# The output projection of a wide attention phase in one piece instead of four quarters

### What does this kernel compute?

```python
def _attn(xq, xc, Wq, Wk, Wv, Wo, bo):
    ...
    q = (xq @ Wq).reshape(B, N, HEADS, D_HEAD)
    k = (xc @ Wk).reshape(B, S, HEADS, D_HEAD)
    v = (xc @ Wv).reshape(B, S, HEADS, D_HEAD)
    scale = D_HEAD ** (-0.5)
    scores = jnp.einsum('bnhd,bshd->bhns', q, k) * scale
    attn = jax.nn.softmax(scores, axis=-1)
    out = jnp.einsum('bhns,bshd->bnhd', attn, v).reshape(B, N, HEADS * D_HEAD)
    return out @ Wo + bo
...
x = _attn(_ln(x, g1, b1), _ln(x, g1, b1), Wq1, Wk1, Wv1, Wo1, bo1) + x
x = _attn(_ln(x, g2, b2), context, Wq2, Wk2, Wv2, Wo2, bo2) + x
x = _geglu_ff(_ln(x, g3, b3), Wp, bp, Wf, bf) + x
```

### What was edited?

```diff
-Y_PARTS = 4
+Y_PARTS = 1
```

### What does the profiler show before the change?

The page is one execution under the profiler, slowest core; times in us unless marked ns, Lnnn a source line. Parts: engine busy times, 40 slices in busy tenths (PEclk is TensorE's granted clock), DMA queues, the critical chain, the costliest instruction groups (busy, mean ns, idle before and its releaser), DMA issues.

```text
span 2295.1 us, 42332 instructions
## 1 busy us (share of the span) xinstructions
PE 2106.7 (92%) x15696; PEld 1529.7 (67%) x15696; DVE 1451.3 (63%) x3359; ACT 1317.4 (57%) x3499; POOL 646.3 (28%) x684
## 2 busy tenths in 40 slices
PE   0899999999988999999989999999999899999997
PEld 0667776676666777766667777766766577777665
DVE  4677676564556776665656776664555476766664
ACT  3555566543466655665666556644445665565565
POOL 0444443100003444430023444330000144443200
PEclk9999999995799999999989999997888999999999
DMA  9201001000000010010000010010000000000000
GB/s 336 94 5 48 19 19 33 10 2 1 1 1 1 1 52 11 20 33 10 7 8 6 15 47 1 19 43 1 1 1 1 1 1 15 11 1 1 1 1 10
DMA packets 14265, 51.03 MB, mean 22 GB/s; under 512 B 1800, under 2 KB 5584, under 8 KB 10896
## 3 DMA queue, kind: packets, MB, share of 16 engines
q1 hardware_dynamic: 14064, 48.33, 6.1%
HBM read 35.74 MB, written 12.58 MB: 21 GB/s over the span
## 4 chain that ended last, share of the span: by engine, by line
PE 75%; DVE 11%; ACT 8%; issue 4%; DMA 2%; SPq 0%; POOL 0%; ACTq 0%; DVEq 0%; POOLq 0%
PE ps_s L814 11%; PE ps_w L891 9%; PE ps_o L910 9%; PE ps_x L712 5%; PE ps_x L639 5%; PE ps_s L872 5%; PE ps_o L930 4%; PE ps_w L834 4%; PE ps_x L641 3%; PE ps_x L640 3%; PE ps_x L755 3%; PE ps_s L853 3%; PE ps_w L639 2%; PE ps_w L640 2%; PE ps_w L641 2%
## 5 line engine op out<-in xcount | busy, mean ns | idle before, releaser
L1277 POOL TENSOR_TENSOR pr<-pr,rden 128x512 f32<-128x512 f32 x512 | 529.5, 1051 | 774.7 <-DVE rden L1237 774.7
L1019 ACT ACTIVATE pr<-ps_s,negmax 128x256 f32<-128x256 f32 x1024 | 476.3, 471 | 457.4 <-DVE negmax L1213 446.7
L1241 DVE COPY pt<-ps_w 128x512 f32<-128x512 f32 x512 | 350.7, 685 | 170.5 <-PE ps_w L891 167.1
L1213 DVE TENSOR_REDUCE negmax<-ps_s 128x2 f32<-128x512 f32 x512 | 350.2, 684 | 122.7 <-PE ps_s L814 122.1
L891 PE MATMUL ps_w<-ident,pr 128*128 128x128 f32 x2048 | 318.4, 278 | 44.5 <-DVE pt L1241 40.4
L814 PE MATMUL ps_s<-qk 64*128 64x256 f32 x2048 | 295.5, 407 | 28.6 <-ACT qk L1050 26.1
L891 PEld LDWEIGHTS ps_w<-ident,pr 128*128 128x128 f32 x2048 | 236.0, 142 | 119.9 <-issue 64.4
L1030 ACT ACTIVATE pr<-ps_s 128x512 f32<-128x512 f32 (+1 forms) x384 | 194.9, 561 | 165.1 <-PE ps_s L872 164.5
L910 PE MATMUL ps_o<-pt,v 128*64 128x256 f32 x2048 | 277.7, 392 | 0.0
L1298 POOL TENSOR_TENSOR rstd<-ve,cols 128x2 f32<-128x2 f32 x80 | 55.8, 698 | 708.3 <-DVE ve L1115 707.9
L814 PEld LDWEIGHTS ps_s<-qk 64*128 64x128 f32 x2048 | 180.8, 188 | 83.8 <-issue 52.2
(11 more groups left out here) (162 smaller groups left out, 3619.4 us busy)
## 6 DMA issues: line engine op xcount, KB each, us to landing
qk_ring<-qk_scratch SPq DMA_DIRECT2D x9, 1024.0 KB, 5.3
qk_scratch<-qk_ring SPq DMA_DIRECT2D x6, 1024.0 KB, 11.2
wo_ring<-in_wo SPq DMA_DIRECT2D x8, 512.0 KB, 3.4
wv_ring<-wv_scratch SPq DMA_DIRECT2D x4, 768.0 KB, 5.1
wv_ring<-wv_scratch SPq DMA_DIRECT2D x3, 1024.0 KB, 4.8
qk_ring<-qk_scratch SPq DMA_DIRECT2D x3, 768.0 KB, 8.0
v<-in_wq SPq DMA_DIRECT2D x3, 512.0 KB, 8.2
qk_scratch<-qk_ring SPq DMA_DIRECT2D x2, 768.0 KB, 17.1
```

Of the source, the lines that this page charges most:

```text
L1019: last = act.activation(weights(u, ab)[:, t, :], scores_bank(u, ab)[:, t, :], ACT.Exp, bias=negmax[:, u % SM_N, ab, t:t + 1], accum_out=de ...
L1213: dve.tensor_reduce(negmax[:, u % SM_N, ab, :], scores_bank(u, ab)[:, :, :], AX.X, ALU.max, negate=True).then_inc(max_ready.sem, 1)
L1241: dve.tensor_copy(turned(u, ab)[:, :], ps_t).then_inc(pt_ready.sem, 1)
L1277: pool.tensor_tensor(w[:, :, :], w[:, :, :], over_den.unsqueeze(2).to_broadcast([P, NT, S]), ALU.mult).then_inc(pn_ready.sem, 1)
```

### What were the times without the change?

| what | before |
| --- | --- |
| time, median of 3 | 2284.16 us |
| profiled execution, its own time | 2296.92 us |
| its span | 2295.1 us |
| PE busy | 2106.7 us (92%) |
| PE weight loads busy (beside PE) | 1529.7 us (67%) |
| DVE busy | 1451.3 us (63%) |
| ACT busy | 1317.4 us (57%) |
| POOL busy | 646.3 us (28%) |
| mean granted PE clock | 0.948 |
| output projection of the wide phases (L712) on PE | 148.0 us, 1024 records |
| chain that ended last | PE 75%, DVE 11%, ACT 8%, issue 4%, DMA 2% |

### Did it help?

The edit cost 4.2% of the run time.

The kernel with the projection in one piece took 2375.68 us (median of 4 runs, 2362.49 to 2395.68), beside 2296.12 us for the kernel before on the same chips (median of 4, 2279.06 to 2317.3). The ratio is 1.0425, with a 95% interval of 1.0372 to 1.0477: slower, and far above the forecast of 2297 us. The profiled executions stand at 2296.92 us (span 2295.1) and 2387.64 us (span 2385.9), 90.8 us apart.

A forecast was written before the change was run, and what follows sets the result against it. It took PE to bound the kernel where the change acts: +17 us of waits in bare steps, less perhaps 4 us from joined bursts and free banks, sum +13 us, giving 2297 us, range 2266 to 2329 us.

The forecast's parts named there:

- PE sets the pace where the change acts: In a wide stretch around the output projections, PE was taken as the limit: busy for 154.97 of 160 us, clock 0.99.
- About 107 us of PE work moves and nothing of it leaves the path: In 32 blocks, three early quarters of 1.16 us each, 96 in all, move into the last quarter's slot; no product is removed.
- A bare step just about holds: A step without its quarter has some 3.8 us of PE work, against 3.18 us of DVE work chained with PE.
- The stall of the other engines behind the burst: During each burst of about 4.4 us in the last quarter's slot, the other engines run dry for some 3 us.
- joined bursts and free banks together: Joining the quarters into one burst and freeing PSUM banks was to give back perhaps 4 us.
- The waits that it expected where layer norm is done: In bare steps where DVE also does layer norm, PE waits for the transposed copy, 0.69 us each.
- A quarter of the 96 ends with a wait of 0.69 us, +17 us: Of the 96 slots the early quarters leave, a quarter become bare steps with a 0.69 us PE wait: 17 us.
- The planner's part: The planner fills part of the emptied slots with v and feed-forward pieces and bares others; no separate size given.
- The rival way: In wide phases, freed slots and second bank let pieces fill PE's waits: 2284 - 38 = 2246 us; faster by over 2%: 0.02.

### Why was the prediction wrong?

**The main cause.** The change does the 16 products of a block's output projection in one burst, in place of four quarters in four steps, which are the first steps of the next block. In 16 of the 32 blocks, called crowded here, other pieces (feed-forward, q, k, layer norm) share those steps; in the other 16, the bare ones, none does. In the crowded blocks PE waits for ACT and DVE, and most of the early quarters stood in these waits and cost nothing; in the burst they cost their full time, and the longer idle of PE in the steps that they left goes with half-clock time. With the products brought together in the 16 crowded blocks alone, all else as before, the kernel took 1.0414 times as long (0.920 mean clock); with them brought together in the 16 bare blocks alone, 1.0025 (0.951). The changed kernel, with both and with the replanned pieces, took 1.0425.

**"PE sets the pace where the change acts", by one wide stretch 97% busy: wrong where it mattered.** That stretch, 120 to 280 us, holds four output projections with all their quarters, all four in bare blocks; the first crowded one begins at 304 us. In the first steps of the last block of the second wide phase, where a crowded projection stands, a feed-forward piece puts two Gelus between Exps on ACT, with two table loads of 1.28 us; its first step is 9.6 us long with PE busy for 7.58. With the first quarter kept and the other three brought together at the end, that step has one quarter less, the clock is still 1.00, and it is still 9.6 us long.

**"About 107 us of PE work moves and nothing of it leaves the path": the step that failed.** It took every quarter as on the path before and after. Many were not on it before: over the 16 crowded blocks, with the burst in them alone, PE's time not busy in the steps concerned went from 24.6 to 57.4 us. The 48 quarters moved there are an estimated 46 us of work, at the 0.95 us by which a bare step got shorter, so by this estimate some 33 of 46 us had been free and were paid for in the burst step. In the block just named the burst step grew by 2.7 us. In the 16 bare blocks the quarters were on the path on both sides, with PE never idle, and these steps went from 261.9 to 259.6 us. (The sum itself is a little off: 96 x 1.16 is 111 us.)

**"A bare step just about holds": right.** Bare steps of about 3.95 us show PE busy all along. The stall of the other engines behind the burst cost nothing in bare blocks either. Joining the quarters gave back 0.1 to 0.2 us in each of these, 2.3 us in all, for a forecast of perhaps 4 us from joined bursts and free banks together. The waits that it expected where layer norm is done did come: in the one block whose early slots hold only a layer norm piece, PE's time not busy went from 1.43 to 3.02 us.

**"A quarter of the 96 ends with a wait of 0.69 us, +17 us": mis-sized, and in other blocks than it had in mind.** PE's time not busy grew by 42 us, from 188.4 to 230.0, and 32 us of it are in the wide phases (73.9 to 106.0). The wait that it named, PE's for the transposed copy on DVE, is the largest part:

```profile
PE ps_w L891 <- DVE pt L1241: 40.4, 58, 2.8
```

```profile
PE ps_w L891 <- DVE pt L1241: 63.1, 65, 3.8
```

These are the totals before and after, with the number of waits and the longest. But with the burst in the 16 bare blocks alone, not one such wait stands in their steps.

**The planner's part: its sign was right, its size is open.** The freed slots did draw pieces in, 311 of 904 came earlier, and they came into the very steps that ACT bound. With the quarters back in place and only the pieces moved, the kernel took 1.0306 times as long, and one head step went from 9.6 to 12.2 us; part of this is that kernel's own, as it has a single PSUM bank for the other pieces while the quarters hold theirs. Single and joint effects overlap, since an empty hole in a head step and a hole filled by pieces that load ACT further lengthen the same stretch. The burst with no other piece moved took 1.0311 or 1.0365, by how long the bank was held, against 1.0425 with the moved pieces too: they come with 0.6 to 1.1% on top of it, and the intervals overlap, so the division stays open.

**The clock: no term at all in the prediction.** It is about as large as the idle time. Half-clock time, 2 x (1 - mean clock) x span, rose from 239 to 367 us. What such time costs is seen in a block whose pieces have the same slots in both kernels, the first of the second narrow phase, here before and after:

```profile
546.40:588.70 42.30, 41.93 (x211) 27.64 (x211) 18.75 (x44) 14.65 (x31) 1.43 (x2) 0.50 0.00 1
```

```profile
574.50:603.10 28.60, 26.04 (x213) 17.33 (x212) 18.60 (x45) 14.62 (x31) 1.43 (x2) 0.94 0.00 1
```

The same block took 42.3 us at the half clock and 28.6 us at 0.94: 13.7 us for 42.3 - 2 x 0.06 x 28.6 = 38.9 us more of half-clock time, or 0.35 us each. By two of the four runs of the changed kernel (spans of 2393.9 us at 0.917 and 2360.7 us at 0.938, so 397 and 293 us of half clock) it is 0.32. At 0.32 to 0.35 the added 128 us are an estimated 41 to 45 us of the 90.8, and the 42 us of idle time are nearly all the rest. The runs that the ratios rest on bear out that the clock goes with the change: the changed kernel's clocks were 0.917 to 0.938 and those of the burst in the crowded blocks 0.920 to 0.928, while the kernel before had 0.947 to 0.969 in the two later comparisons.

The Trainium skill, "TensorE: Matmul & The Clock Gate", section "HAM oscillation — how this bites in real kernels", says that PE waiting between groups of matmuls drops the gate to half rate and that the groups after it then run at it. The crowded block named above agrees in kind: in the changed kernel the clock fell after PE had waited 3.4 us in one piece, to a mean of 0.87 in the first step and 0.78 in the next. But the waits of one block don't settle its clock. In one execution with the burst in the crowded blocks alone, two blocks with the same pieces, one in each half of the batch, had the same waits of PE, 5.78 and 5.76 us not busy and 2.5 us the longest; one had a clock of 0.87, the other 1.00, and took 2.5 us less:

```profile
352.87:379.83 26.96, 21.18 (x143) 16.24 (x143) 11.73 (x25) 14.87 (x44) 7.83 (x8) 0.87 0.00 1
1523.95:1548.37 24.42, 18.66 (x143) 14.41 (x143) 11.72 (x25) 14.86 (x44) 7.82 (x8) 1.00 0.00 1
```

What holds is the sum over the 16 crowded blocks: no half clock at all in these steps before, about 85 us with the burst there, about 17 us with the first quarter left in its place and the other 12 products at the end.

What stays open on the clock: most of the added half-clock time lies in the narrow phases, where PE is busy nearly all the time at either level, as in the block above. In the profiled executions they took 891 to 905 us in the four kernels with whole bursts in the crowded blocks (the changed one among them), and 838 to 861 us in the four that kept at least a quarter in those head steps (the one before among them). In the four crowded stretches that stand in the first block after each change from wide to narrow the clock is 1.00 before and between 0.62 and 0.80 with the burst there, so part of the low clock begins in these steps; what exactly the clock follows, and why a low one lasts for tens of us in one execution and not in another, was not tested.

**The rival way, that the free slots and the second bank would take waits away (2246 us)**, didn't come about: the longest waits were longer, and with no other piece moved, holding the bank for one slot in place of seven gave nothing outside of the intervals (1.0311 for 1.0365).

### What carries over to other kernels?

Before filler work is moved, look at each step that it leaves: where another engine sets the step's length, as ACT does where it changes tables, the filler is free, and it is paid in full where it goes if PE sets the pace there. One stretch 97% busy says nothing of such steps elsewhere: here it held bare blocks alone; a window for each kind of step does show them. And keep matmul work spread over waits rather than in one piece after them: here leaving a single quarter in its early place cut the half clock in the steps concerned from about 85 to 17 us and the loss of the kernel from 3.65% to 1.6%.

### What did the runs show of the hardware?

- The same block of work took 42.3 us with the clock at 0.50 and 28.6 us at 0.94: it took 1.48 times as long, not twice. Part of the reason is that at the higher clock PE waits for others in some steps (2.6 us not busy, against 0.4 us); but its busy time for the same records, too, rose only 1.61 times, from 26.04 to 41.93 us.
- A half-clock stretch can last although PE is busy: 41.93 of 42.30 us in that block at 0.50. Being busy by the profile's measure didn't bring the clock back there.
- The waits of a block don't tell its clock: with the burst in the crowded blocks alone, half clock came in a block whose longest wait of PE was 2.5 us, and stayed away in its twin with the same waits (0.87 and 1.00).
- The kernel before alone varied from 2260.05 us at a mean clock of 0.969 to 2336.79 us at 0.926 over 20 executions, so a difference of 1% on this kernel needs several runs of each.
